# A graph network on one core: in the second layer the first edge product is given a second buffer and runs one block further ahead

### What is the reference?

```python
def _L1_gnn_ref(x, edge_index, edge_attr, W1, b1, W2, b2, Ws, bs, Wn, bn):
    src, dst = (edge_index[0], edge_index[1])
    h = jax.nn.relu(edge_attr @ W1.T + b1)      # (200000, 17) -> (200000, 96)
    w = h @ W2.T + b2
    msg = w * x[src]
    agg = jax.ops.segment_sum(msg, dst, num_segments=x.shape[0])
    return jax.nn.relu(x @ Ws.T + bs + agg @ Wn.T + bn)
...
x = _layernorm(x + _L0_gnn_ref(x, edge_index, edge_attr_32, ...))
x = _layernorm(x + _L1_gnn_ref(x, edge_index, edge_attr_17, ...))
```

### Which lines change?

`hT` has two buffers, used by turns (`u % 2`). In the second layer the list of stages has a hole between the first product and the second, so the first product is made three blocks ahead of the aggregation and the turning four blocks. The first product of block u + 3 is placed behind the aggregation of block u; before, the first product of block u + 2 stood in front of it. ScalarE takes the relu of a block before the copy of the next block's turned attributes in this layer. The first layer keeps its order. The small tiles `be_left` and `be_part`, used only at the start, now lie in `hT`'s memory.

```diff
-        hT = sb("hT", [D + 1, BLOCK])
+        hT = sb("hT", [D + 1, 2, BLOCK])
...
-                        last = nc.tensor.matmul(ps_feat[h][:, k * D:(k + 1) * D], hT[:, j * P:(j + 1) * P], V2_s[:, :],
+                        last = nc.tensor.matmul(ps_feat[h][:, k * D:(k + 1) * D], hT[:, u % 2, j * P:(j + 1) * P], V2_s[:, :],
...
-                    else:
+                    elif stages[ahead - n] is not None:
                         stages[ahead - n](t * RING + v, v % RING, s)
...
-                        for n in range(1, ahead + 1):
+                        stage_of(t, u, 1)
+                        aggregate(u, s, *rounds.reach(u), messages_ready)
+                        for n in range(2, ahead + 2):
                             stage_of(t, u, n)
-                        aggregate(u, s, *rounds.reach(u), messages_ready)
-                        stage_of(t, u, ahead + 1)
...
-            edges(1, F1, (hidden, features1), lambda s, h: pe.wait_ge(joined, s * 2 + (RING + h + 1)))
+            edges(1, F1, (hidden, None, features1), lambda s, h: pe.wait_ge(joined, s * 2 + (RING + h + 1)))
...
+                        if layer:
+                            post_next()
+                            turn_next()
+                        else:
+                            turn_next()
+                            post_next()
...
-                    act.wait_ge(feat_made, s * 2 + (RING + h - 1))
-                    nc.scalar.activation(hT[0:D, h * HALF * P:(h + 1) * HALF * P], ps_h[h][0:D, :], ACT.Relu,
+                    act.wait_ge(feat_made, s * 2 + (RING + h - 3))
+                    nc.scalar.activation(hT[0:D, u % 2, h * HALF * P:(h + 1) * HALF * P], ps_h[h][0:D, :], ACT.Relu,
...
-            edges(1, x1, 3, turned1, hidden_units, {1: lambda c, n: input1(c, n), 2: lambda c, n: hidden1(n), 3: lambda c, n: deviations1(c)})
+            edges(1, x1, 4, turned1, hidden_units, {1: lambda c, n: input1(c, n), 2: lambda c, n: hidden1(n), 3: lambda c, n: deviations1(c)})
```

More of the change, by code:

```diff
@@ L124, in gnn_two_layers_kernel @@
         pick3 = sb("pick3", [P, P], bf16)
-        be_left = sb("be_left", [3, 3, HALF * D])
-        be_part = sb("be_part", [3, 3, HALF * D], bf16)
         W1_s = sb("W1_s", [D, D])
@@ L178, in gnn_two_layers_kernel @@
         eaT = sb("eaT", [P, 2, 2 * P])
-        hT = sb("hT", [D + 1, BLOCK])
+        hT = sb("hT", [D + 1, 2, BLOCK])
+        BE = 3 * HALF * D
+        be_all = hT[0:3, :, :].rearrange("p v n -> p (v n)")
+        be_left = be_all[:, 0:BE].rearrange("p (k n) -> p k n", k=3)
+        be_part = be_all[:, BE:BE + BE // 2].bitcast(bf16).rearrange("p (k n) -> p k n", k=3)
         rel_far = sb("rel_far", [P, TILES])
@@ L627, in _ @@
             pool.wait_ge(consts_set, 8)
-            nc.gpsimd.memset(hT[D:D + 1, :], 1.0).then_inc(consts_set, 1)
+            nc.gpsimd.memset(hT[D:D + 1, :, :], 1.0).then_inc(consts_set, 1)
             pool.wait_ge(consts_set, 9)
@@ L974, in one_round, with turn_next, post_next @@
                                     rounds.chunk_done()
[L975 to L982, removed]
+                        def turn_next():
+                            v = u + ahead
+                            if not (final and v >= RING):
+                                r = t + v // RING
+                                columns = layer == 0 and v % RING == 0 and not (isinstance(r, int) and r < COL_FROM)
+                                turned(t * RING + v, v % RING, t * RING + (v + layer * BLOCKS), r if columns else None)
+                        def post_next():
+                            v = u + ahead - 1
+                            if not (final and v >= RING):
+                                post(t * RING + v, v % RING, t * RING + (v + layer * BLOCKS))
+                        if layer:
[4 more added lines that the diff above has]
+                            post_next()
                         if u == ROW_U and not final:
```

### What did one profiled run look like?

One profiled execution on the slowest core, in us unless ns is written; L12 is line 12 of the kernel. 1 busy time (PEld: TensorE's weight loads), 2 busy tenths in 40 slices (PEclk: granted clock), 3 DMA queues, 4 the chain that ended last, 5 costly groups with the idle time before them and its releaser, 6 DMA issues.

```text
span 3876.4 us, 95581 instructions
## 1 busy us (share of the span) xinstructions
PE 2626.9 (68%) x15238; PEld 2187.7 (56%) x15239; DVE 1652.1 (43%) x8195; ACT 783.0 (20%) x2130; POOL 2868.7 (74%) x3085
## 2 busy tenths in 40 slices
PE   4655555555555565565478778887878787878787
PEld 3433343343333343343377777777777777777776
DVE  3355565555556565565522332323233322232233
ACT  2212121211212122121611211111111111111111
POOL 7777777777777777777477777777777777777775
PEclk8877777777778777777557776777677777777777
DMA  4322222222222222222322222222222222222221
GB/s 107 72 55 56 56 55 55 56 56 56 55 55 56 55 56 57 55 55 52 112 47 51 52 54 54 52 50 54 52 50 52 54 54 52 52 54 54 51 53 44
DMA packets 207889, 219.84 MB, mean 57 GB/s; under 512 B 96554, under 2 KB 159328, under 8 KB 207624
## 3 DMA queue, kind: packets, MB, share of 16 engines
q0 software_dynamic: 95808, 147.35, 18.1%
q1 hardware_dynamic: 100840, 68.05, 6.3%
q10 hardware_dynamic: 10976, 2.13, 0.3%
HBM read 207.61 MB, written 9.60 MB: 56 GB/s over the span
## 4 chain that ended last, share of the span: by engine, by line
PE 29%; issue 20%; POOL 12%; ACTq 12%; DVE 9%; DVEq 8%; SPq 3%; ACT 3%; DMA 2%; POOLq 0%
POOL g L640 12%; PE bank L738 10%; ACTq L403 9%; PE bank L749 9%; PE bank L760 8%; DVEq L416 5%; DVE xgT L419 5%; ACTq L401 2%; SPq L403 2%; DMA g<-in_x_dram,idx 2%; ACT hT L1026 1%; DVE g L1241 1%; PE bank L719 1%; DVEq L361 1%; PE bank L806 1%
## 5 line engine op out<-in xcount | busy, mean ns | idle before, releaser
L640 POOL DMA_INDIRECT g<-x_rows,idx x1519 | 1437.1, 946 | 486.7 <-issue 477.2
L640 POOL DMA_INDIRECT g<-in_x_dram,idx x1475 | 1397.1, 947 | 456.8 <-issue 441.6
L760 PEld LDWEIGHTS bank<-onehot,g 128*96 128x96 f32 x6272 | 835.6, 222 | 117.1 <-issue 110.5
L760 PE MATMUL bank<-onehot,g 128*96 128x96 f32 x6272 | 828.1, 304 | 4.5 <-issue 4.5
L749 PE MATMUL bank<-V_s,hT 97*128 97x96 f32 x3136 | 496.9, 324 | 361.8 <-ACT hT L1026 194.9
L419 DVE COPY xgT<-spare 96x4 uint8 x4928 | 546.6, 198 | 444.5 <-issue 444.1
L749 PEld LDWEIGHTS bank<-V_s,hT 97*128 97x128 f32 x3136 | 464.4, 234 | 431.3 <-issue 259.0
L728 PE MATMUL bank<-be_rows,pick 128*128 128x384 bf16 x392 | 172.9, 441 | 687.1 <-DVE g L1241 514.9
L738 PE MATMUL bank<-eaT,V_pad 68*96 68x128 f32 x3136 | 541.1, 346 | 4.5 <-ACT eaT L922 4.5
L922 ACT COPY eaT<-bank 128x256 f32<-128x256 f32 (+1 forms) x392 | 146.0, 372 | 1954.8 <-PE bank L719 1175.9
L738 PEld LDWEIGHTS bank<-eaT,V_pad 68*96 68x96 f32 x3136 | 505.8, 221 | 4.9 <-ACT eaT L922 4.9
(11 more groups left out here) (111 smaller groups left out, 1103.9 us busy)
## 6 DMA issues: line engine op xcount, KB each, us to landing
gx<-in_x_dram SPq DMA_DIRECT2D x3528, 0.4 KB
gx<-x_rows SPq DMA_DIRECT2D x3528, 0.4 KB
gx<-in_x_dram ACTq DMA_DIRECT2D x2744, 0.4 KB
gx<-x_rows ACTq DMA_DIRECT2D x2744, 0.4 KB
ea<-in_edge_attr_dram SPq DMA_DIRECT2D x196, 128.0 KB
g<-x_rows,idx POOLq DMA_INDIRECT x1519
g<-in_x_dram,idx POOLq DMA_INDIRECT x1475
ea<-in_edge_attr_dram SPq DMA_DIRECT2D x196, 68.0 KB
```

What stands on the lines that cost most here:

```text
L640: nc.gpsimd.indirect_dma_start(out=g[:, u, j * D:(j + 1) * D], out_offset=None, in_=table[:, :], in_offset=bass.IndirectOffsetOnAxis(ap=id ...
L760: last = nc.tensor.matmul(ps_agg[0:D, 0:WINDOW], g[:, u, j * D:(j + 1) * D], of[:, j, :], start=(j == 0), stop=(j == TILES - 1))
```

### How fast was the old version?

| | us |
|---|---|
| median of three runs | 3896.26 |
| lowest, highest | 3887.43, 3896.31 |
| the profiled execution, its own time | 3878.29 |
| its span | 3876.4 |
| mean granted TensorE clock, share of full speed | 0.748 |

### What was predicted before the run?

The prediction took GpSimd's gathers to bound the second layer, TensorE's chain close behind. From 3896 us it took 12 for stops, 3 for the tail and 6 for the median's extra stops: 3875 us, between 3860 and 3894.

### Faster or slower?

New time over old: 0.9879, so faster.

| | before | after |
|---|---|---|
| median of 4 runs, us | 3896.28 | 3852.78 |
| lowest, highest | 3887.43, 3918.84 | 3851.22, 3853.64 |
| profiled execution, its own time | 3878.29 | 3852.38 |
| its span | 3876.4 | 3850.5 |
| GpSimd: first gather of the second layer starts | 1933.9 | 1930.4 |

The ratio of after to before is 0.9879, 95% interval 0.9837 to 0.9921: 1.2% faster. It is not the quotient of the two medians, which is 0.9888. The medians lie 43.5 us apart, twice the 21 us forecast. Besides being lower, the times have drawn together: they lie within 2.4 us, those of before within 31 us.

A forecast was written before the change was run, and what follows sets the result against it.

The forecast's parts named there:

- the 21 us forecast: Whole kernel: the predicted gain, from 12 us of stops, 3 of the tail and 6 of the median's distance.
- GpSimd bounds the second layer: Second layer: GpSimd's 1519 gathers fill nearly all of 1921 us, with TensorE's chain second but close behind.
- The product in the forecast: Second layer's gathers: 1519 x 1.25 = 1895 us of 1921 us, the rest, about 25 us, lost in stops.
- What the change saves: TensorE's loop, second layer: the second product's 130 waits for the relu, 175.4 us in 1700 us, about 1.35 us each.
- It counts only where GpSimd stops: Second layer: time saved on TensorE helps only at GpSimd's stops; some 12 of 25 us expected back.
- the 25 us of one profiled execution: Second layer's gathers: time lost in GpSimd's stops because TensorE frees a slot too late; some 12 us expected back.
- the 18 us by which the median stood above that execution: Unprofiled median against profiled execution: read as more GpSimd stops, with about 6 us expected back.
- The opening stop: Near the start of the second layer's gathers: a GpSimd stop of 5.06 us, expected mostly to remain.
- the saving, 4 us in a round of 38.8 us: TensorE's loop, second layer: relu waits of about 1.35 us each, some 4 us per round, taken out.
- The tail behind the last gather: End of the second layer: 8.3 us from last gather's end to last window's addition, 2 to 4 us expected back.
- The wait for joins: TensorE, second layer: 131.0 us in 1700 us, put down to single-row transfers; stays and takes part of the saving back.
- The way to the slower side: TensorE waits longer for single rows, its clock falls, GpSimd stops 1 us about every third round: 3912 us; slower, chance 0.07.

### Why was the prediction right on the side and too small in size?

The main cause of the 43.5 us is this: TensorE's loop waited for a relu that stood needlessly behind a copy on ScalarE, and so freed the gather slots late; with the relu off the loop GpSimd gathers back to back. 49 of the 53 stops over 0.5 us in two profiles of the kernel before ended 0.8 us after the aggregation that frees the slot; one stop is left after. With ScalarE's two steps exchanged and nothing else, the kernel took 3854.1 us, against 3852.8 us for the whole change and 3896 to 3901 us before.

- GpSimd bounds the second layer, TensorE's chain is close behind. Right. The 1519 gathers took 1920.6 us in the first profile of the kernel before, 1945.7 us in a second, and 1899.2 us after, where every pause but one is 0.3 us. The product in the forecast is off: 1519 x 1.25 us is 1899 us and not 1895, so 22 us and not 25 were left for stops; counted one by one, the 12 stops over 0.5 us held 19.9 us beyond the usual 0.3 us each.
- What the change saves is TensorE's wait for the relu, 175 us in 1700 us. Right. It is gone, and VectorE's join waits for gathered rows 192 times in those 1700 us, where it had waited once.
- It counts only where GpSimd stops. Right, and it is why removing 175 us of waits in those 1700 us gives 43 us in all.
- The failed step is the size of those stops. The forecast took the 25 us of one profiled execution as the loss, gave half of it back, and of the 18 us by which the median stood above that execution only a third. Both shares were guesses. The second profile of the kernel before, at 3904.7 us, shows that such a distance is stops as well: its gathers took 25.1 us longer for 26.4 us of time. Nearly all stops went: one pause of 2.86 us is left where there had been one of 5.06 and eleven others of over 0.5 us (41 in the second profile). The opening stop, which was to stay for the most part, lost nearly half. The account of the 43.5 us: 25.9 us between the profiled executions (21.5 in the gathers, 3.4 in the layer's start, 1.0 in the tail), and the 18.0 us from the profiled execution to the median before, less 0.4 us of the same after. That those 18.0 us are stops rests on the second profile; the runs at the median have no trace.
- The step behind it: the forecast had the saving, 4 us in a round of 38.8 us, but never set it against the loss per round. The stops held 20 us in the first profile and 48 us in the second, in 49 rounds: 0.4 to 1.0 us a round. A saving of four times that and more could be expected to end nearly all of them and not half; that it did is measured, that the comparison per round is the reason is argued.
- The tail behind the last gather, forecast to give 2 to 4 us: mis-sized. From the last gather's end to the last window's addition it went from 8.3 to 5.6 us, but the last chunk behind it ran longer (15.3 against 13.6 us from that addition to the end of the span), so 1.0 us was left between the two profiles.
- The wait for joins, 131.0 us in 1700 us, stays and takes part of the saving back. It stayed, 243.9 us after, but cost nothing that can be seen: GpSimd no longer stopped behind it. And it was misread: it hangs not on the arrival of the single rows but on the normalising of a node chunk on VectorE, which waits some 6.8 us for ScalarE, busy issuing single rows, in all 20 of the waits over 5 us.
- The way to the slower side, longer waits for joins and a lower clock in them: the first half came, the second did not. The long waits, 6.3 to 6.6 us before, were mostly 6.8 to 7.2 after. But the mean granted clock of the 11 us behind a wait of over 5 us had been 0.50 to 0.56 in all 20 cases, and after the change it was 0.69 and above in 15 of 16. Over the whole execution it was 0.746 against 0.748.
- Which part does it was not asked in the forecast. The exchange on ScalarE alone gave 3854.1 us, all of it. The second buffer alone gave 3892.1 us, nothing. The aggregation in front of the first product, alone, gave 3887.8 us, 0.35%. The longer lead with its buffer and placement but the copy still first gave 3854.6 us, also all of it; the lead in the old placement with the copy first was not run. The same lead, relu first, with the first product in front of the aggregation gave 3866.0 us, 13 us less than all: there that product waits for the relu of the block before to leave its bank, 100.4 us in 1700 us.

### What carries over to other kernels?

When a fast producer and a consumer share a ring and neither is shown to wait much, compare who waits for whom: if the consumer never waits for the data, it is the one that trails, and a small saving in its loop can remove nearly all of the producer's stops, not a share of them. Set the saving per round against the loss per round. Look first at the order of the steps on the engine in between: a step whose input is ready may stand behind one whose input is late, and exchanging the two lines did here what a second buffer and a deeper pipeline did. And when the median lies far above the profiled execution, profile again before the losses are sized.

### What did the runs show of the hardware that was not expected?

- The spread of the times went with the margin of TensorE's chain. The kernel before went from 3880.14 to 3925.31 us in 16 runs, the slowest at a mean granted clock of 0.729, the fastest at 0.738, the two levels being 1.2 and 2.4 GHz. The changed kernel went from 3851.22 to 3853.64 us at 0.746 to 0.751. The low clock stands ahead of the stops, not only behind them: the 11 us before each of the 53 stops of the kernel before had a mean of 0.50 to 0.67. It is not enough for a stop, though. With the longer lead but the copy still first, four runs at 0.736 to 0.741, clocks like those of before, took 3852.5 to 3855.6 us.
- A stop of GpSimd that the profile calls "issue" ended 0.8 us after the last instruction of the aggregation that freed its slot, in 49 of the 53 stops over 0.5 us. By that distance it can be put down to TensorE.
- A gather is 0.94 us on GpSimd, but its rows land later: behind the last gather, which ended at 3829.60 us, the join that needed it started at 3831.21 us, 1.6 us later. The Trainium skill says in Perfetto Trace Analysis, section DMA Instruction — SWDGE (GPSIMD), that the end shown for such an instruction is that of making its descriptors, not of moving the data; the trace agrees, with these 1.6 us.
- Issuing single rows keeps ScalarE from its other work: 20 of them took 6.4 us, and a relu whose input was ready at 2106.39 us started at 2111.48, 0.4 us after the last of them (the kernel with only ScalarE's steps exchanged). Through a step of the normalising it holds up VectorE too, 150.3 us in 22 waits from 2100 to 3800 us of the kernel before.
